# Output projection of self attention: one f32 product replaced by three products of f16 high and low parts

**Trace summary.** The page is one execution under the profiler, slowest core; times in us unless marked ns, Lnnn a source line. Parts: engine busy times, 40 slices in busy tenths (PEclk is TensorE's granted clock), DMA queues, the critical chain, the costliest instruction groups (busy, mean ns, idle before and its releaser), DMA issues. The chain is left out here.

```text
span 702.5 us, 13362 instructions
## 1 busy us (share of the span) xinstructions
PE 587.9 (84%) x4272; PEld 371.0 (53%) x4272; DVE 493.5 (70%) x861; ACT 428.5 (61%) x822; POOL 218.7 (31%) x251
## 2 busy tenths in 40 slices
PE   2688999999999999999987657799999999999610
PEld 0444555555555555455442313488888888885300
DVE  4525777796877968779674737987776767773765
ACT  2455766776668666686653442567878777774222
POOL 2111343242333423433222200343333332310773
PEclk9899999999999999999998666999999999999855
DMA  9101010110110101191002001599999999982685
GB/s 314 39 16 47 1 56 5 31 32 15 46 30 5 55 15 34 66 299 64 16 0 106 0 15 26 226 310 322 314 333 324 328 332 327 324 287 73 195 246 154
DMA packets 32273, 95.35 MB, mean 136 GB/s; under 512 B 5168, under 2 KB 5808, under 8 KB 28528
## 3 DMA queue, kind: packets, MB, share of 16 engines
q1 hardware_dynamic: 26352, 76.31, 32.2%
q0 software_dynamic: 5888, 18.62, 8.4%
HBM read 74.20 MB, written 20.71 MB: 135 GB/s over the span
## 5 line engine op out<-in xcount | busy, mean ns | idle before, releaser
L1053 POOL TENSOR_TENSOR q_e<-q_e,qrec 128x512 f32<-128x512 f32 x64 | 66.8, 1043 | 165.4 <-DVE qrec L906 159.0
L1668 DVE SCALAR_TENSOR_TENSOR w_l<-gu_raw,w_h 128x1024 f16<-128x1024 f32 x52 | 61.4, 1221 | 44.0 <-ACT w_h L1433 44.0
L1771 POOL DMA_INDIRECT xg<-x_rows,at_x x52 | 51.3, 987 | 64.3 <-POOL at_x L1787 39.5
L901 DVE TENSOR_REDUCE qsum<-q_e 128x8 f32<-128x512 f32 x64 | 43.3, 677 | 26.3 <-ACT q_e L688 25.9
L696 ACT ACTIVATE x_q<-px 128x512 f32<-128x512 f32 x64 | 38.0, 594 | 38.4 <-PE pf L517 26.3
L504 PE MATMUL px<-ident,q_e 128*128 128x128 f32 x256 | 43.7, 296 | 18.9 <-POOL q_e L1053 18.6
L668 ACT ACTIVATE k_e<-pk,kmx 128x512 f32<-128x512 f32 x64 | 44.1, 689 | 23.7 <-DVE kmx L883 23.3
L688 ACT ACTIVATE q_e<-q_e 128x512 f32<-128x512 f32 x64 | 40.3, 630 | 28.9 <-DVE q_e L896 28.9
L1433 ACT ACTIVATE w_h<-gu_raw 128x1024 f16<-128x1024 f32 x52 | 51.9, 1045 | 0.6 <-DMA gu_raw<-wgu_dram 0.3
L504 PEld LDWEIGHTS px<-ident,q_e 128*128 128x128 f32 x256 | 29.6, 147 | 38.3 <-POOL q_e L1053 26.0
L883 DVE TENSOR_REDUCE kmx<-pk 128x1 f32<-128x512 f32 x64 | 43.4, 679 | 8.7 <-PE pk L446 8.6
(11 more groups left out here) (256 smaller groups left out, 1499.6 us busy)
## 6 DMA issues: line engine op xcount, KB each, us to landing
gu_raw<-wgu_dram SPq DMA_DIRECT2D x26, 1024.0 KB, 6.2
dn_raw<-wdn_dram SPq DMA_DIRECT2D x26, 512.0 KB, 7.7
y_rows<-ysb SPq DMA_DIRECT2D x52, 192.0 KB, 7.2
y_rows<-zero SPq DMA_DIRECT2D x1, 6144.0 KB, 26.8
xt_st<-xt_dram SPq DMA_DIRECT2D x8, 256.0 KB, 2.8
ctx_st<-ctx_dram SPq DMA_DIRECT2D x8, 256.0 KB, 2.5
x_st<-x_dram SPq DMA_DIRECT2D x8, 256.0 KB, 2.8
ctxt_st<-ctxt_dram SPq DMA_DIRECT2D x8, 256.0 KB, 2.6
```

Source lines behind the costliest of these rows:

```text
L901: dve.tensor_reduce(qsum[:, u, :], q_e[:, u % 2, :].rearrange("p (h d) -> p h d", d=XD), AX.X, ALU.add).then_inc(s_qsum, 1)
L1053: pool.tensor_tensor(q, q, qrec[:, u, :].unsqueeze(2).to_broadcast([128, XH, XD]), ALU.mult).then_inc(s_qnorm, 1)
L1668: dve.scalar_tensor_tensor(w_l[:, s, lo:hi], gu_raw[:, s, lo:hi], WS, w_h[:, s, lo:hi], ALU.mult, ALU.subtract).then_inc(s_gul, 1)
L1771: pool.indirect_dma_start(xg[0:LANES, q], None, x2_rows, bass.IndirectOffsetOnAxis(ap=at_x[0:LANES, q:q + 1], axis=0)).then_inc(s_ldx[q], 16)
```

**Old kernel.**

- median of 3 runs: 703.59 us (702.36 to 706.02)
- the profiled execution's own time, its span: 704.3 us, 702.5 us
- PE busy: 587.9 us, 84% of the span
- DVE busy: 493.5 us, 70%
- ACT (ScalarE) busy: 428.5 us, 61%
- POOL (GpSimd) busy: 218.7 us, 31%
- DMA: 136 GB/s mean
- `out_proj` on PE, 8 pairs: 29.6 us busy, 6.8 us idle ahead of it

**Computes.**

```python
def attn(x, Wq, Wk, Wv, Wo):
    ...
    scores = jnp.einsum('bkgqd,bkmd->bkgqm', qg, k) / np.sqrt(HEAD_DIM)
    scores = jnp.where(causal, scores, -jnp.inf)
    attn = jax.nn.softmax(scores, axis=-1)
    out = jnp.einsum('bkgqm,bkmd->bkgqd', attn, v)
    out = out.reshape(b, NHQ, s, HEAD_DIM).transpose(0, 2, 1, 3).reshape(b, s, HIDDEN)
    return out @ Wo

x = layernorm(x + attn(x, Wq, Wk, Wv, Wo))
x = layernorm(x + xattn(x, ctx_4096, ...))
x = layernorm(x + ffn(x, ...))
```

**Change tried.**

`wo` is split once, in the first iteration, into `wo_h` (f16 of 64 times `wo`, on ACT) and `wo_l` (the rest, on DVE). In each pair ACT copies `o_t` to `o_h` in f16 and DVE makes `o_l`, the rest. PE then accumulates three terms, `o_h wo_h + o_h wo_l + o_l wo_h`, 12 matmuls of f16 where there were 4 products of f32, and begins when both parts are there. The residual addition takes the factor 1/64 into the same instruction.

```diff
+        s_oh, s_ol, s_woh, s_wol = (sem(n) for n in ("s_oh", "s_ol", "s_woh", "s_wol"))
 ...
                 def out_proj(j):
-                    pe.wait_ge(s_ot, j + 1)
-                    for r in range(REP):
-                        mm = pe.matmul(pa[:, 1024:1536], o_t[:, r].rearrange("p b q -> p (b q)"), wo[:, r, :],
-                                       start=(r == 0), stop=(r == REP - 1))
+                    if not due(j):
+                        pe.wait_ge(s_wol, 1)
+                    pe.wait_ge(s_oh, j + 1)
+                    pe.wait_ge(s_ol, j + 1)
+                    for i, (o, w) in enumerate(((o_h, wo_h), (o_h, wo_l), (o_l, wo_h))):
+                        for r in range(REP):
+                            mm = pe.matmul(pa[:, 1024:1536], o[:, r].rearrange("p b q -> p (b q)"), w[:, r, :],
+                                           start=(i == 0 and r == 0), stop=(i == 2 and r == REP - 1))
                     mm.then_inc(s_wo, 1)
 ...
+                def o_high(j):
+                    act.wait_ge(s_ot, j + 1)
+                    if due(j):
+                        act.wait_ge(s_wo, j)
+                    act.activation(o_h[:], o_t[:], ACT.Copy).then_inc(s_oh, 1)
 ...
(ACT, iteration: behind q_out, ahead of k_out)
+                        if not follows(j) and u == 2:
+                            act.activation(wo_h[:], wo[:], ACT.Copy, scale=WS).then_inc(s_woh, 1)
(ACT, iteration: behind k_out, ahead of k_exp)
+                        if attend and au == 7:
+                            o_high(j + 1)
 ...
                 def o_norm(j):
                     dve.wait_ge(s_arec, j + 1)
                     if due(j):
-                        dve.wait_ge(s_wo, j)
+                        dve.wait_ge(s_ol, j)
 ...
+                def o_low(j):
+                    dve.wait_ge(s_oh, j + 1)
+                    if due(j):
+                        dve.wait_ge(s_wo, j)
+                    dve.tensor_tensor(o_l[:], o_t[:], o_h[:], ALU.subtract).then_inc(s_ol, 1)
+
                 def norm1_stats(j):
 ...
-                    dve.tensor_tensor(y1[:], pa[:, 1024:1536], x_st[:], ALU.add).then_inc(s_ln1, 1)
+                    dve.scalar_tensor_tensor(y1[:], pa[:, 1024:1536], 1 / WS, x_st[:], ALU.mult, ALU.add).then_inc(s_ln1, 1)
 ...
(DVE, iteration: behind o_norm, k_max, q_max and q_less of unit 7)
                             if au == 7:
+                                o_low(j + 1)
                                 norm1_stats(j + 1)
 ...
+                        if not follows(j) and u == 3:
+                            dve.wait_ge(s_woh, 1)
+                            dve.scalar_tensor_tensor(wo_l[:], wo[:], WS, wo_h[:], ALU.mult, ALU.subtract).then_inc(s_wol, 1)
```

More of the change, by code:

```diff
@@ L95, in decoder_layer @@
         wo = sb_pairs("wo", [128, REP, H])
+        wo_h = sb_pairs("wo_h", [128, REP, H], F16)
+        wo_l = sb_pairs("wo_l", [128, REP, H], F16)
         xwq_h = sb_pairs("xwq_h", [128, H], F16)
@@ L124, in decoder_layer @@
         o_t = sb_pairs("o_t", [128, REP, 2, S])
+        o_h = sb_pairs("o_h", [128, REP, 2, S], F16)
+        o_l = sb_pairs("o_l", [128, REP, 2, S], F16)
         y1 = sb_pairs("y1", [128, H])
```

**Predicted.** PE was taken to bound the steady pairs: 2.6 us later start less 0.94 us removed loses 1.7 us, 12 us over seven pairs, plus 0.6 us for the first: 716 us. With 2 us for clock, 718 us, range 711 to 728.

**Outcome.** Slower: a run takes 3.4% more time than it did.

The changed kernel takes 727.85 us (median of 4 runs, 726.08 to 728.48) against 704.25 us before (median of 4 runs, 702.36 to 706.02): a ratio of 1.0341, 95% interval 1.0319 to 1.0362. It is 23.6 us slower. The profiled execution took 726.08 us, with a span of 724.2 us.

A forecast was written before the change was run, and what follows sets the result against it.

The forecast's parts named there:

- TensorE bounds the kernel here, and the removed work counts: Steady pairs: PE's stream is nearly gapless; twelve f16 matmuls take about 2.6 us instead of 3.54, removing 0.94 us a pair.
- The work of the split has no price beyond the wait: On ACT and DVE: wo's split falls where they wait anyway, costing nothing; o_high and o_low count only through PE's later start.
- The wait: Before the projection: PE waits for both parts, starting at 224.8 instead of 222.2, 2.6 us later; net loss 1.7 us a pair.
- The clock: After the 3.3 us hole: some pairs may run slower briefly, up to about 2 us each; 2 us added in all.
- The opposite way, that later waits absorb the delay: Later PE waits shrink by the delay, so only 0.94 us of eight pairs counts: 696 us; faster given 0.04.

**Why the prediction was right in its direction and too low in its size.**

The main cause of the slowdown of 23.6 us: TensorE, which works in order, stands still until ScalarE and VectorE have made both f16 parts of the attention output, and the idle time then costs it its clock. In a steady pair the wait from the end of the attention output to the projection's first matmul grew from 0.06 us to 2.98 us, and the projection itself, which should have shrunk from 3.54 us to 2.6 us, took 3.86 us because most of its matmuls ran at the lower clock. Over the seven steady pairs the wait less the shorter product makes 13.4 us and the clock 11.6 us. With only the wait for the low part moved behind the eight matmuls that don't need it, and all other work kept, the kernel took 707.11 us instead of 727.85; with the wait kept and its idle time filled by other matmuls it took 716.83 us.

- **TensorE bounds the kernel here, and the removed work counts: right, a little too high.** With the twelve f16 matmuls alone, fed straight by one VectorE instruction and the low part set to zero, they held TensorE 2.60 us in place of 3.54, as forecast, and the kernel took 696.15 us, 7.4 us less than the kernel before, which took 703.58 us when timed beside it. That this is so near to eight times 0.94 us, 7.5 us, is partly luck: a steady pair became 0.73 us shorter, and part of the rest was gained behind the pairs, where other matmuls happened to run at the upper clock.
- **The work of the split has no price beyond the wait: right.** With ScalarE and VectorE making both parts in each pair but TensorE multiplying the unsplit f32 operands, the kernel took 701.48 us. The extra work of these engines is not the cause; its place ahead of TensorE's next step is.
- **The wait: right in mechanism, a little short.** The forecast laid the high part behind ScalarE's copy of the keys and the low part behind VectorE's subtraction of the query maximum, and that is the order in the trace. It put the wait at 2.6 us and it is 2.9 us. The low part's subtraction was priced at 0.69 us and took 1.00 us: it has two operands in SBUF, and a GpSimd instruction on SBUF ran beside it (233.71 to 234.75, the subtraction from 234.30). In the first pair, with GpSimd idle, the same instruction took 0.69 us, and in the second, beside GpSimd for 0.35 us (90.70 to 91.05) where it was 0.45 us (234.30 to 234.75), it took 0.91 us. The Trainium skill states this in "SBUF — State Buffer", section "Who interferes with whom": a VectorE instruction with two SBUF inputs contends with a GpSimd instruction that reads SBUF; the trace agrees, 1.00 us against 0.69 us. Net of the shorter product a pair loses 1.98 us where 1.7 us had been forecast: 46.68 us against 44.70 us, read from the run that filled the hole with other matmuls and so kept the clock. Summed over the seven pairs of the changed kernel, 20.0 us of added wait less 6.6 us of shorter product are 13.4 us, where 12 us had been forecast; the first pair lost 0.5 us (4.12 us from the attention output to the next product against 3.60), where 0.6 us had been forecast.
- **The clock: this step failed.** The forecast allowed it 2 us in all, on the thought that only some pairs would fall to the lower level. All seven steady pairs did, and the projections alone spent 29.8 us where full clock gives 18.2 us: 11.6 us. With twelve matmuls of constants run in the idle time, nothing else changed, the granted clock of the pairs stayed at 1.00 and the kernel took 716.83 us (714.39 to 719.08), 11.0 us less than the changed kernel, although it does more work. That is the size of the miss: without its clock term the forecast's own sum was 716 us, and 716.83 us is what the kernel takes when the clock holds. The rows that the forecast leaned on, two stretches of the sparse first pair, could not say how often a hole inside dense work costs the clock.
- **The opposite way, that later waits absorb the delay: it did not happen.** Between one projection and the next in steady pairs the stretch grew by the delay and was not shortened elsewhere (47.95 us against 44.70, 3.25 us more, of which the wait and the projection make 3.24); only 2.4 us came back behind the last pair (25.4 us behind at the last projection, 23.0 us at the last gate), part of it because the lower clock fell elsewhere: one set of 16 matmuls took 3.65 us after and 5.35 us before.

At the lower level, 1.2 GHz, the changed kernel's projection loads its weights 0.43 us apart (235.82, 236.25, 236.68), and at 2.4 GHz its matmuls are 0.215 us apart. The Trainium skill, "TensorE: Matmul & The Clock Gate", section "Wait — 56ns, not 53.3ns?", gives 426.7 ns and 215.7 ns for 512 columns; the trace agrees.

**What to carry to other kernels.**

Splitting an operand into high and low parts made the product shorter (2.60 us in place of 3.54), but the split stood between the operand and an engine that works in order, and cost more than it gave. So price the whole chain through the queues of the splitting engines, and let the product begin with the terms that need only the high part; here even that did not beat f32 (707.11 us against 703.58, timed side by side), as the high part alone came 1.3 us late. Then ask what the idle time does to the clock: here a wait of 2.9 us in dense work cost 1.3 to 2.5 us of clock on top in each of seven pairs, 11.6 us on top of 20.4 us of waiting. To part the two costs, fill the hole with matmuls of constants and time it.

**What was not expected of the hardware.**

More matmuls made the kernel faster: 96 matmuls more, 11.0 us less, because they kept the granted clock at 1.00 from one projection to the next, where the changed kernel had 0.92 to 0.96. And an idle time of 1.98 us was sometimes enough to lose the clock, and one of 2.61 us, in the changed kernel's first pair, was not: with the wait for the low part moved, two of eight projections fell to the lower level a moment after they began and lost 1.2 and 1.4 us, while the other six, one of them behind 2.41 us of idle time, ran at the upper level. What tells these pairs apart was not settled.
